# Second quad's keys issued earlier, third quad's x later, and routing in batches of four tiles

## What was changed

The gather of the first quad's second value half moves from ahead of the loop into it, behind the second quad's keys, and the load of the third quad's x moves behind the second quad's values and the first expert weights. The batches of eight tiles become batches of four, and all batches but the last six are dealt out over four steps.

```diff
-BATCH_SIZES = [8] * 5 + [4] * 4 + [2] * 4
+BATCH_SIZES = [4] * 14 + [2] * 4
...
     if k >= len(BATCHES) - QUICK:
         return 1
-    return 4 if BATCHES[k][1] > 4 else 2
+    return 4
...
             load_x(0)
             load_x(1)
             spread_v(0, 1)
-            gather_v(0, 1)
-            load_x(2)
             for g in range(QUADS):
                 spread_k(g + 1)
-                if g:
-                    gather_v(g, 1)
+                gather_v(g, 1)
                 spread_q(g + 1)
                 spread_v(g + 1, 0)
                 gather_v(g + 1, 0)
...
                     if quad == g:
                         e, n = k // 2, k % 2
                         sp.dma_start(wall_words[:, e, n * F:(n + 1) * F], (w1, w2)[n][:, e, :]).then_inc(w_in[k], 16)
+                if g == 0:
+                    load_x(2)
                 load_x(g + 3)
```

## What the kernel has to compute

```python
q, k, v = (x @ W + b, split into 16 heads of 8)
scores = einsum('bhqd,bhkd->bhqk', q, k) / sqrt(8)
allowed = (j <= i) & (i - j < 32)
attn = softmax(where(allowed, scores, -1e30))
x = layernorm(x + (attn @ v) @ Wo + bo)
logits = x @ gate_w                       # 8 experts
top_w, top_idx = top_k(logits, 2); top_w = softmax(top_w)
y = sum over the 2 chosen e of top_w[e] * (gelu(x @ w1[e] + b1[e]) @ w2[e] + b2[e])
x = layernorm(x + y)
```

## Baseline

| what | value |
|---|---|
| time, median of 3 | 643.52 us |
| profiled execution: its own time, its span | 646.17 us, 644.3 us |
| busy in the span: TensorE, VectorE, ScalarE, GpSimd | 87%, 74%, 61%, 54% |
| granted TensorE clock, 16 to 32, 32 to 48, 48 to 64 us | 0.89, 0.79, 1.00 |
| DMA share of the same stretches | 0.82, 0.66, 0.54 |
| step 4 on TensorE, first score matmul to that of step 5 | 41.48 to 48.91, 7.4 us |
| step 8 on TensorE, the same work for a later tile | 62.01 to 66.55, 4.5 us |
| TensorE busy, 100 to 200 us and 200 to 300 us | 96.0 us, 91.2 us |

### Profiler output for the unedited kernel

The page is one execution under the profiler, slowest core; times in us unless marked ns, Lnnn a source line. Parts: engine busy times, 40 slices in busy tenths (PEclk is TensorE's granted clock), DMA queues, the critical chain, the costliest instruction groups (busy, mean ns, idle before and its releaser), DMA issues.

```text
span 644.3 us, 26221 instructions
## 1 busy us (share of the span) xinstructions
PE 562.8 (87%) x10193; PEld 417.4 (65%) x10193; DVE 478.0 (74%) x1462; ACT 391.0 (61%) x918; POOL 347.2 (54%) x354
## 2 busy tenths in 40 slices
PE   4879999999999988989770799999999999983995
PEld 2546666566666655656550599999999999971331
DVE  8536686777878777877887498888888888852664
ACT  3436665666676655656541477776777777751676
POOL 9300104545444434677665077676667666873774
PEclk9879999999999998999985699999999999995999
DMA  3865777677788768775524688788778788835793
GB/s 87 161 121 103 146 151 173 151 171 174 180 144 185 190 146 152 129 191 131 132 78 105 201 281 270 272 273 272 263 267 289 264 270 272 273 112 201 208 276 100
DMA packets 126818, 121.90 MB, mean 189 GB/s; under 512 B 46866, under 2 KB 105301, under 8 KB 126695
## 3 DMA queue, kind: packets, MB, share of 16 engines
q1 hardware_dynamic: 116374, 102.28, 58.0%
q0 software_dynamic: 8640, 17.06, 9.6%
q10 hardware_dynamic: 1680, 0.87, 0.6%
HBM read 40.68 MB, written 28.12 MB: 107 GB/s over the span
## 4 chain that ended last, share of the span: by engine, by line
PE 60%; issue 9%; POOL 9%; DMA 8%; SPq 6%; DVE 5%; ACT 1%; POOLq 0%; ACTq 0%; DVEq 0%
PE pO L1316 10%; PE pT L1203 9%; PE pO L1222 6%; PE pS L1302 5%; PE pT L1302 5%; PE pS L1193 5%; POOL zs L637 4%; PE pS L1209 3%; DMA VB<-vwin 3%; SPq L448 3%; PE pC L1140 3%; PE pC L1154 3%; PE pM L1233 2%; POOL area L646 2%; POOL area L652 2%
## 5 line engine op out<-in xcount | busy, mean ns | idle before, releaser
L637 POOL DMA_INDIRECT zs<-E,dst x142 | 150.8, 1062 | 83.4 <-DVE dst L1096 34.5
L613 POOL DMA_INDIRECT xs<-Y,pos x128 | 125.0, 976 | 125.9 <-PE pS L1193 93.9
L715 ACT COPY PT<-pT 128x512 f32<-128x512 f32 x128 | 74.9, 586 | 87.6 <-PE pT L1203 84.3
L1316 PE MATMUL pO<-area 128*128 128x128 f16 x1704 | 110.6, 219 | 0.0
L1316 PEld LDWEIGHTS pO<-area 128*128 128x128 f16 x1704 | 101.1, 98 | 0.8
L869 DVE TENSOR_REDUCE nmax<-pS 128x8 bf16<-128x512 f32 x128 | 87.4, 683 | 12.8 <-PE pS L1193 12.8
L1091 DVE SCALAR_TENSOR_TENSOR area<-VB,area 128x1024 f16<-128x1024 f32 x71 | 87.0, 1226 | 2.4
L1203 PE MATMUL pT<-ident,E 128*128 128x128 f32 x512 | 87.0, 294 | 1.9 <-issue 1.9
L1222 PEld LDWEIGHTS pO<-VB,PT 128*32 128x32 f32 x4096 | 45.9, 113 | 56.1 <-issue 49.7
L721 ACT ACTIVATE E<-pS 128x512 f32<-128x512 f32 x128 | 76.8, 602 | 3.4 <-PE pS L1209 3.4
L1089 DVE TENSOR_SCALAR area<-VB 128x1024 f16<-128x1024 f32 x71 | 49.8, 701 | 23.3 <-ACT VB L782 23.2
(11 more groups left out here) (191 smaller groups left out, 1006.6 us busy)
## 6 DMA issues: line engine op xcount, KB each, us to landing
area<-wall SPq DMA_DIRECT2D x71, 546.0 KB, 3.7
E<-xs SPq DMA_DIRECT2D x71, 132.0 KB
VB<-vwin SPq DMA_DIRECT2D x64, 144.0 KB
area<-zs SPq DMA_DIRECT2D x16, 512.0 KB, 4.7
area<-k_nat SPq DMA_DIRECT2D x90, 64.0 KB
Q<-q_nat SPq DMA_DIRECT2D x45, 128.0 KB
vwin<-v_nat SPq DMA_DIRECT2D x32, 144.0 KB
xT<-xT_in_dram SPq DMA_DIRECT2D x16, 256.0 KB, 5.3
```

Of the source, the lines that this page charges most:

```text
L613: nc.gpsimd.indirect_dma_start(xs, bass.IndirectOffsetOnAxis(ap=pos[:, c, t:t + 1], axis=0), Y[:, t, 0:ROW], None).then_inc(rows_out[t % B ...
L637: nc.gpsimd.indirect_dma_start(zs, bass.IndirectOffsetOnAxis(ap=dst[:, u, n:n + 1], axis=0), zrow[:, v, n, :], None, bounds_check=TOPK * T ...
L715: nc.scalar.copy(PT[:, t % 2, a, :, :].rearrange("p j q -> p (j q)"), pT[:, a, :]).then_inc(probsT_done, 1)
L1316: last = nc.tensor.matmul(o, hp[:, v, c, n * P:(n + 1) * P], wts2[:, part, c, :], start=False, stop=(c == FC - 1 and part == 0 and hp is Hl))
```

## Expected

It took the start of attention to be bound by the sync engine's one queue of transfers. From 643.5 us, 4.3 gained at the start and 1.2 lost to the batches gave 640.4; predicted 640.5 us, range 637.5 to 644.2.

## Timing with the edit

The kernel now needs 0.6% more time.

Of 42 runs of each kernel the median rose from 645.70 to 651.76 us; the ratio is 1.006, with a 95% interval of 1.0034 to 1.0086. Single runs of either kernel spread widely (638.41 to 658.08 us before, 641.82 to 662.18 us after). The ratio compares the runs within 1.5% of each kernel's fastest, 28 of 42 before and 20 of 42 after, which is why it is smaller than the 1.009 of the two medians, and the profiled execution of the changed kernel, 660.75 us, is not among them. The change made the kernel slower by 0.6%, about 3.9 us (6.1 us by the medians of all runs).

What follows compares the result with a forecast made beforehand.

Steps and rivals of the forecast that it cites:

- the start, which was to give 4.3 us: First attention steps: gain of 4 to 4.5 us, entered in the sum as 4.3, of 6.7 us at most.
- The queries' stall of 3.8 us vanishes: Before step 4: TensorE's 3.81 us wait for the second quad's queries vanishes, as they are issued some 3.5 us earlier.
- The late x costs a new wait of 2 us, so the start gives 4 to 4.5 us: Step 4's key projection: third quad's x lands near 43.5 to 44, wanted near 41.8; 2 us wait, start gains 4 to 4.5.
- The slow clock goes away in part: Step 4: about 2.9 us of lowered TensorE clock could go, but the new 2 us wait for x keeps part.
- The keys ahead of the value gather are harmless: Start of attention: second quad's keys issued inside the wait on the v (0,1) write; no cost given for this.
- Batches of four cost about 1.2 us at step 54: Step 54: last ordinary batch's tally falls with the first urgent batch's chain, both rank there; 1.2 us added to the sum.
- The sign of the sum: Whole kernel: 643.5 - 4.3 + 1.2 = 640.4 us, the batches counted as a 1.2 us cost.
- The wait before the first urgent rank: Step 54: this wait, 1.75 us before the change, should grow by about 1 us.
- The strongest way to a slower time: Start: third quad's x 4 to 5 us late, stall given back, row maxima delayed, ending at 645; slower had chance 0.12.
- the rival that the loss comes from later stalls, whatever the start does: Later attention, from a follow-up's forecast: start stalls harmless, chance stalls later cost; ratio 1.006 to 1.010; no chance given.

## Afterwards

### Why the prediction was wrong

I forecast 640.5 us against 643.52, that is 3.0 us or 0.5% faster; the kernel is 0.6% slower, 3.9 us. In what follows a step is the work on one tile of 128 tokens and ends where its output projection starts on TensorE, the second quad is tiles 4 to 7, whose first scores open step 4, and the old batches are those of before the change (eights, fours and twos). The new order has the second quad's keys ahead of the gather of values and x of the third quad behind the second quad's values; x early puts only that load back, right behind the gather; x late alone moves only that load and leaves the keys as they were.

**The main cause.** x of the third quad now stands in the sync engine's queue behind the wait for the write of the second quad's values, so it arrives 3 to 5 us after TensorE wants it. The stall of 3.8 us for the second quad's queries was not removed but exchanged for one of 3.2 to 5.4 us for x. In all four traces with the late load TensorE waits for x in step 4 (3.2, 5.4, 5.2 and 5.3 us); in none of the three others with the load early, nor before the change, does it. So the start, which was to give 4.3 us, ends 1.2 to 3.4 us later than before the change at step 5. That the order of transfers makes the kernel slower, and not the batches, is shown by the times: against the kernel before, the new order with the old batches gives a ratio of 1.0127 (95% interval 1.0088 to 1.0165), the batches of four with the old order 0.9961 (0.9917 to 1.0005). With the old batches the late load is what costs: the same new order with only x early gives 0.9988 (0.9936 to 1.0040), and the intervals are apart. With batches of four the same pair gives 1.0043 (0.9996 to 1.0090) and 1.0017 (0.9966 to 1.0068), which do not separate. Why the forecast gain is missing is therefore shown; how the late load turns into a loss of 3.9 us is not, as said below under what stays open.

**Step by step.**

- *The queries' stall of 3.8 us vanishes.* Right for the change as a whole, where it is 0.4 us or less, but the early keys by themselves do not do it; it takes the late x. With x late alone the stall is 1.4 us and step 4 starts at 39.95 us instead of 41.48. With the keys early and x early, step 4 starts at 42.41 us with the old batches and 42.23 us with batches of four, later than before the change, although the keys leave some 6 us earlier.
- *The late x costs a new wait of 2 us, so the start gives 4 to 4.5 us.* This step failed: the wait was 3.2 to 5.4 us, and the start gave nothing. I put the issue of x at 40.7 us (taking 3.8 us off 45.02 gives 41.2), the arrival at 43.5 to 44 and the need at 41.8. With the new order and the old batches the trace has, in its timeline and its chain of waits:

```profile
38.04 0.41 PE L1192 MATMUL pS<-area,Q 112*32 112x128 f16 x16 [0.36 <-DMA Q<-q_nat]
...
40.79 0.45 SPq L404 DMA_DIRECT2D xT<-xT_in_dram  x1
...
45.71 2.07 PE L1139 MATMUL pC<-xT,Wk 128*128 128x512 f32 x2 [5.16 <-DMA xT<-xT_in_dram]
```

```profile
40.79 4.88 DMA xT<-xT_in_dram
```

  The issue came as forecast, but x took 4.88 us and came at 45.67, and TensorE wanted it from about 40.6. So the wait was 5.2 us, 1 us of the error being in the need and 2 us in the landing. The landing took 4.8 to 5.1 us in all four traces with x late. The trace before the change had a transfer of queries of 6.03 us and a write of values of 4.76 us, so the 3 us that I allowed were below what it offered. The need came earlier than the removed stall alone would bring it, because the first part of step 4 then ran at the full clock (1.00 from 36 to 44 us, against 0.65 and 0.50 from 40 to 48 us before the change): 2.5 us from its first scores to the need for x, against 4.2 us (41.48 to 45.65).
- *The slow clock goes away in part.* It did not. TensorE's granted clock is the first figure behind the five engines' busy times and counts; the tables are with the new order and the old batches first, and then before the change:

```profile
44.00:48.00 4.00, 2.29 (x3) 0.65 (x3) 0.00 (x0) 0.18 (x1) 0.00 (x0) 0.50 0.64 206
48.00:52.00 4.00, 4.00 (x77) 2.84 (x76) 2.79 (x7) 1.58 (x3) 0.00 (x0) 0.65 0.12 33
```

```profile
44.00:48.00 4.00, 4.00 (x40) 1.64 (x38) 0.71 (x3) 1.32 (x3) 0.00 (x0) 0.50 0.90 232
48.00:52.00 4.00, 4.00 (x111) 2.78 (x111) 2.96 (x9) 2.61 (x5) 0.00 (x0) 0.99 0.40 114
```

  The lower clock now lasts into step 5, which ends 1.2 to 3.4 us later than before in the four traces with x late, where I had it about 4 us earlier.
- *The keys ahead of the value gather are harmless.* I did not price this. The gather of the first quad's second value half leaves at 27.6 to 28.0 us, against 27.38 before, but behind 384 KB of keys, and the values arrive about when step 3 wants them: the wait was 3.25, 0, 0.8, 0.3 and 0.2 us in the five traces with the keys early. Where x was early too, the value matmuls paused 2.4 us, and step 3 ended 4.0 and 4.2 us later than before. The wait of step 4 has then only moved into step 3, and with keys early, x early and the old batches the time is that of before (0.9988).
- *Batches of four cost about 1.2 us at step 54.* The sign of the sum was wrong. The batches alone measured 0.9961 (0.9917 to 1.0005), that is 2.5 us less, not shown to be faster but without a loss. The two batches do rank together, and steps 55 to 65 take 52.1 to 54.7 us in the four traces with batches of four, against 50.9 to 53.1 in the four without, 1.5 us more on the mean though the ranges overlap. The wait before the first urgent rank, which I had growing by 1 us, stayed at 1.75 us. What I left out is the stretch before it: steps 46 to 54 take 39.9 to 42.3 us instead of 42.9 to 47.5, 3.7 us less on the mean.
- *The strongest way to a slower time.* I had named x coming 4 to 5 us late, together with delayed row maxima, and gave all slower outcomes a chance of 0.12. Its first half is what happened. Of its second half the trace with the batches of four alone shows nothing: TensorE waits 1.4 us for row maxima between 60 and 345 us, against 1.7 us before.

For the batches of four, these are the tables by stretch, of the kernel before and then of the one with batches of four alone, each with the end of step 45 to that of step 54 in its first line and on to step 65 in its second; after the length stand busy time and count of PE, PEld, DVE, ACT, POOL, then clock, DMA share, GB/s:

```profile
239.60:285.50 45.90, 42.32 (x1030) 27.73 (x1029) 37.12 (x141) 27.88 (x58) 26.23 (x30) 0.96 0.80 160
285.50:336.40 50.90, 41.80 (x1093) 28.21 (x1093) 41.34 (x181) 27.53 (x53) 36.26 (x42) 0.97 0.46 117
```

```profile
241.30:281.20 39.90, 39.46 (x1021) 26.44 (x1021) 34.84 (x133) 27.77 (x58) 18.84 (x22) 1.00 0.77 171
281.20:335.00 53.80, 45.83 (x1101) 30.55 (x1097) 42.33 (x185) 27.82 (x53) 35.84 (x41) 0.87 0.43 111
```

GpSimd runs 22 instructions there instead of 30 (18.84 us busy instead of 26.23) and VectorE 133 instead of 141: in the old batching the last batch of eight is still sending out its rows when the first batches of four begin, two tiles a step, while with fours alone one tile goes out a step and the earlier rows are already gone. That the lighter load on GpSimd, VectorE and the DMA engines is what shortens the stretch fits all eight traces but was not isolated.

**What stays open.** The ratio of 1.006 is 3.9 us. The lag at step 5 (1.2 to 3.4 us) and the 2.5 us that the batches seem to give back make -1.3 to 0.9 us together, so 3 us or more of the loss are not accounted for at the start. Nor is a lag at the start a loss at the end by itself: with x late alone step 5 ends 3.39 us late and step 20 no longer does. And the two kernels with the new order and the old batches, x late and x early, end step 5 only 0.5 us apart (54.23 and 53.76 us) but step 32 7.5 us apart (186.55 and 179.10 us). The rest is thus later in the attention stage, where every kernel, that of before too, has waits for VB, the gathered values, and pauses without a recorded cause, some followed by a low clock. In the first trace of the changed kernel this one and what followed it put 7.3 us on steps 27 and 28:

```profile
159.69 0.64 PE L1221 MATMUL pO<-VB,PT 128*32 128x18 f32 x32 [3.09 <-DMA VB<-vwin]
```

Three other kernels wait at the same step: 2.91 us in the whole change with x early, 1.60 us with the new order and the old batches, 1.40 us with x late alone. The kernel before, the one with batches of four alone, the one with keys early, x early and the old batches, and the second trace of the changed kernel do not. So this stall is not tied to the late x, and the rival that the loss comes from later stalls, whatever the start does, is not ruled out. Whether the new start makes them more frequent can't be told from one or two traces of each kernel.

### What to carry to other kernels

In a queue that issues in a fixed order, price a transfer that moves back by what it will stand behind, above all by waits for a transfer's own completion: here the load's new place lay behind a write that took 4.9 to 8.5 us. Take the landing time from the slowest like transfer in the same busy stretch and not from a quiet one, and set it against the time of need after the removed stall, since a removed stall moves every later need forward, and by more than its own length where it also ends a slow clock. Before counting a stall as gained, look for the next input that TensorE needs and when it would arrive; and where single runs spread by 3%, a change of half a per cent needs some dozens of runs and more than one trace.

### What the runs showed of the hardware

The value matmuls of one tile paused 2.4 us after 23 of 32 in both kernels with keys and x early. Timeline of TensorE in the kernel with keys early, x early and the old batches, 35 to 40 us:

```profile
36.10 0.38 PE L1221 MATMUL pO<-VB,PT 128*32 128x18 f32 x23 [0.29 <-DMA VB<-vwin]
38.86 0.34 PE L1221 MATMUL pO<-VB,PT 128*32 128x18 f32 x9 [2.38 <-issue]
```

The page of DMA queues of the same kernel, 35 to 39.5 us (packets, MB, share of the 16 engines), has one packet of the instruction queue while the engines are full:

```profile
q1 hardware_dynamic: 816, 0.62, 100.5%
q8 instruction: 1, 0.02, 2.5%
```

In all eight traces a packet of this queue leaves between 26.1 and 26.8 us. The next one leaves at 32.1 to 33.3 us in the six traces without the pause, but at 35.7 us here and at 35.6 us in the other kernel that pauses. This suggests that TensorE waited for its next instructions behind data, which no run here tested; the profile does not say for which engine the packet was. The Trainium skill, "Runtime: NRT & Kernel Launch", section "Instruction fetch mechanics", says that each engine's instructions are streamed in by DMA in blocks of 16 KiB and that crossing into the next block is mostly hidden; the packet's size agrees, and the 2.4 us pause, if it is this, was not hidden.

The write of the second quad's first value half to HBM is one whose completion the queue waits for. Before the change, in the timeline of the sync engine's queue, 6.64 us pass from its issue to that of the gather behind it:

```profile
35.85 0.61 SPq L466 DMA_DIRECT2D vwin<-v_nat  x1
42.49 1.31 SPq L475 DMA_DIRECT2D VB<-vwin  x2
```

The same 144 KB took 4.9 to 8.6 us in the four traces with x late, and 9.2 and 9.3 us in the two with keys and x early. The Trainium skill, "Perfetto Trace Analysis", section "DMA Instruction — HWDGE (DVE, Sync)", says that the semaphore is only raised once the write is confirmed and that this can be surprisingly long for a target in HBM. The lengths fit; how much of them is the confirmation, and how much the time behind other transfers, these traces do not split.
